# A transformer tower's last expert layer: weights and token numbers travel with the rows, results are added into the output by accumulating scatters

### What is the reference?

```python
def _L1_ffn_ref(x, Wr, Wg, Wu, Wd, Sg, Su, Sd):
    xt = x.reshape(T, H)                                   # T = 1088, H = 256
    scores = jax.nn.softmax(xt @ Wr, axis=-1)              # 8 experts
    topk_w, topk_idx = jax.lax.top_k(scores, 2)
    topk_w = topk_w / (topk_w.sum(axis=-1, keepdims=True) + 1e-20)
    g = jax.nn.silu(jnp.einsum('th,ehd->etd', xt, Wg))     # d = 512
    u = jnp.einsum('th,ehd->etd', xt, Wu)
    out_all = jnp.einsum('etd,edh->eth', g * u, Wd)
    gathered = out_all[topk_idx, tok, :]
    out = jnp.sum(gathered * topk_w[..., None], axis=1).reshape(B, S, H)
    shared = jax.nn.silu(x @ Sg) * (x @ Su) @ Sd
    return out + shared
h = h + _L1_ffn_ref(_layernorm(h), ...)                    # the tower's last line
```

### What was edited?

`route` now writes four marks behind each normalized row (weight difference, second weight, token number, first expert), and the two scatters write rows of 260 numbers. The buffers in DRAM are cleared with a blank row whose token number lies beyond the output, so that rows that hold no token are skipped by the scatter's bounds. In the last stage SyncE stores all of `h_all` at once. All shared tiles come first: the 612 tokens of groups 4 to 9 are cut into five tiles of 122 or 123. ScalarE's copy of a routed tile's result scales each row by its weight, and GpSimd adds every tile into the output by an accumulating DMA, each after the one before has landed. The gathers, the weighing and the table of places are gone.

```diff
 # route, VectorE (main loop)
-                V.tensor_copy(view(picked[:tk], (2 * i + u) * 6, [1, 2]), ixf[u][:tk, :])
-                V.tensor_copy(view(picked[:tk], (2 * i + u) * 6 + 2, [1, 2]), mx8[u][:tk, 0:2])
+                V.tensor_copy(xn_row[u][:tk, FIRST:FIRST + 1], ixf[u][:tk, 0:1])
+                mark(V.tensor_copy(pc[u][:tk, :], mx8[u][:tk, 0:2]))
                 yield
                 dve.wait_ge(counted_rows, nth(i, 0, 1, u))
+                wait()
+                TS(xn_row[u][:, ROW:ROW + 1], xn_row[u][:, ROW:ROW + 1], float(2 * TOK), None, ALU.add)
+                mark(STT(psum[u][:tk, :], pc[u][:tk, 0:1], 1e-20, pc[u][:tk, 1:2], ALU.add, ALU.add))
                 mark(TT(place[u][:tk, :], held[:tk, :], PS[u][:tk, 0, 16:16 + NE1], ALU.add))
                 wait()
+                mark(V.reciprocal(rps[u][:tk, :], psum[u][:tk, :]))
...
+                TT(xn_row[u][:tk, W1:W1 + 1], pc[u][:tk, 1:2], rps[u][:tk, :], ALU.mult)
+                STT(xn_row[u][:tk, DW:DW + 1], pc[u][:tk, 0:1], pc[u][:tk, 1:2], rps[u][:tk, :], ALU.subtract, ALU.mult)
...
-                V.tensor_copy(view(picked[:tk], (2 * i + u) * 6 + 4, [1, 2]), row_f[u][:tk, :])
 # route, GpSimd
                     G.indirect_dma_start(xs_d, bass.IndirectOffsetOnAxis(row_u[u][:tk, j:j + 1], 0),
-                                         xn[u][:tk, :], None).then_inc(scattered[u], 16)
+                                         xn_row[u][:tk, :], None).then_inc(scattered[u], 16)
 # expert_phase
-    TILE = ([("shared", TAIL_TILES + n) for n in range(LEAD_TILES)] + [("routed", j) for j in range(TILES)]
-            + [("shared", g) for g in range(TAIL_TILES + LEAD_TILES, GROUPS)])
+    FIRST_TOK = TAIL_TILES * TOK
+    SHARED = -(-(B * S - FIRST_TOK) // 128)
+    CUTS = [FIRST_TOK + (B * S - FIRST_TOK) * n // SHARED for n in range(SHARED + 1)]
+    TILE = [("shared", n) for n in range(SHARED)] + [("routed", j) for j in range(TILES)]
 # SyncE
+        sp.wait_ge(shared_added, TAIL_TILES)
+        for g in range(GROUPS):
+            sp.dma_start(out_d[g * TOK:g * TOK + rows_of(g), :], h_all[:rows_of(g), g, :]).then_inc(out_stored, 16)
...
-            store(j)
-        for g in range(GROUPS):
-            sp.wait_ge(summed, g + 1)
-            sp.dma_start(out_d[g * TOK:g * TOK + rows_of(g), :], h_all[:rows_of(g), g, :]).then_inc(out_stored, 16)
-        sp.wait_ge(out_stored, GROUPS * 16)
+        for u in UU:
+            sp.wait_ge(y_stored[u], (ALL - u + 1) // 2 * 16)
 # ScalarE
         def copy_y(t):
             j = TILE[t][1]
             act.wait_ge(downed, t + 1)
-            if j >= 2:
-                act.wait_ge(y_stored[j % 2], j // 2 * 16)
-            A(y[j % 2][:], PS[t % 2][:, 0, 256:512], ACT.Copy).then_inc(y_copied, 1)
+            if t >= 2:
+                act.wait_ge(y_stored[t % 2], t // 2 * 16)
+            if routed(t):
+                act.wait_ge(row_marked, j + 1)
+                A(y[t % 2][:], PS[t % 2][:, 0, 256:512], ACT.Copy, scale=weight[:, j:j + 1]).then_inc(y_copied, 1)
+            else:
+                n = tokens_of(j)[1]
+                A(y[t % 2][:n, :], PS[t % 2][:n, 3, 0:E], ACT.Copy).then_inc(y_copied, 1)
 # GpSimd
-        for g in range(GROUPS):
-            n = rows_of(g)
-            for k in (0, 1):
-                at = (2 * g + k) * E
-                G.indirect_dma_start(rows[:n, at:at + E], None, y_d, ...).then_inc(fetched[g // 4], 16)
+        pool.wait_ge(out_stored, GROUPS * 16)
+        for t in range(ALL):
+            j = TILE[t][1]
+            pool.wait_ge(y_copied, t + 1)
+            if t:
+                pool.wait_ge(y_stored[(t - 1) % 2], ((t - 1) // 2 + 1) * 16)
+            if is_shared(t):
+                first, n = tokens_of(j)
+                G.dma_start(out_d[first:first + n, :], y[t % 2][:n, :], accum_op=ALU.add).then_inc(y_stored[t % 2], 16)
+            else:
+                G.indirect_dma_start(out_d, bass.IndirectOffsetOnAxis(row_no[:, j:j + 1], 0), y[t % 2][:], None,
+                                     bounds_check=B * S - 1, oob_is_err=False, compute_op=ALU.add).then_inc(y_stored[t % 2], 16)
 # VectorE, with each routed tile's rows
             V.tensor_copy(xsT[u][:], PS[u][:, 0, 0:256]).then_inc(r_copied, 1)
+            at = slice(j, j + 1)
+            V.tensor_copy(row_no[:, at], x[:, ROW:ROW + 1])
+            link(STT(first[:, at], x[:, FIRST:FIRST + 1], tno[:, at], x[:, DW:DW + 1], ALU.is_equal, ALU.mult))
+            TT(weight[:, at], first[:, at], x[:, W1:W1 + 1], ALU.add).then_inc(row_marked, 1)
...
-            link(add(0))
-            add(1).then_inc(summed, 1)
```

More of the change, by code:

```diff
@@ L46 @@
 QH = SEQS * H1
+MARKS = 4
+DW, W1, ROW, FIRST = range(E, E + MARKS)
 M_PARTS = [range(3 * p, 3 * p + 3) for p in range(CAP // 3)]
@@ L94 @@
 }
-PACKS["route"] = [("turner", 128), ("tri", TOK), ("ones", TOK), ("eight", NE1), ("step_e", NE1),
+PACKS["route"] = [("turner", 128), ("tri", TOK), ("ones", 128), ("row_marks", 3 * MARKS), ("eight", NE1), ("step_e", NE1),
                   ("fills", FULL), ("tile_no", TILES), ("tile_row", TILES)]
@@ L104 @@
 TAIL_TILES = 4
-LEAD_TILES = 2
 AHEAD = 4
@@ L255, in all_groups, with tower_kernel @@
     weave(in_turn(k(1, PAIRS - 1, "back_last"), r(1, PAIRS - 1, "route_last")), placed(at["shared"], shared()))
-def tower_kernel(nc, xp_d, packs_d, masks_d, experts_d, xs_d, y_d, out_d):
+def tower_kernel(nc, xp_d, packs_d, masks_d, experts_d, xs_d, out_d):
     with ExitStack() as ctx, ExitStack() as phase1:
@@ L271, in tower_kernel @@
         h_all = keep("h_all", [128, GROUPS, E])
-        picked = keep("picked", [128, GROUPS * 6])
         held = keep("held", [128, NE1])
+        xn_row = [keep(f"xn_row{u}", [128, E + MARKS]) for u in (0, 1)]
+        row_u = [keep(f"row_u{u}", [128, 2], U32) for u in (0, 1)]
         xT_all = keep("xT_all", [128, KC * GROUPS * TOK])
@@ L292, in tower_kernel @@
         identb = masks[:, 2 * TOK:]
-        zeros = sb("zeros", [128, E])
+        blank = sb("blank_row", [128, E + MARKS])
         wgk = sb("gate_weights", [128, GATES * KC * 128])
@@ L300, in tower_kernel @@
         h = two("h", [128, E])
-        xn = two("xn", [128, E])
+        xn = [t[:, 0:E] for t in xn_row]
         xa = two("xa", [128, E])
@@ L330, in tower_kernel @@
         chose, both, place = two("chose", [128, 2 * NE1]), two("both", [128, NE1]), two("place", [128, NE1])
-        row_f, row_u = two("row_f", [128, 2]), two("row_u", [128, 2], U32)
+        pc, psum, rps = two("pc", [128, 2]), two("psum", [128, 1]), two("rps", [128, 1])
+        row_f = two("row_f", [128, 2])
         U = [pack["area0"], area]
@@ L426, in _ @@
                 sp.dma_start(pack[k], packs_d[k]).then_inc(landed["late"], 16)
-            sp.wait_ge(pool_ready, 1)
+            sp.wait_ge(pool_ready, 3)
             sp.wait_ge(landed["late"], 32)
             for e in range(NE1):
-                sp.dma_start(xs_d[e * REGION:(e + 1) * REGION, :].rearrange("(p n) e -> p n e", p=128),
-                             view(zeros[:], 0, [0, FULL], [1, E])).then_inc(cleared, 16)
+                sp.dma_start(xs_d[e * REGION:(e + 1) * REGION, :].rearrange("(n p) e -> p n e", p=128),
+                             view(blank[:], 0, [0, FULL], [1, E + MARKS])).then_inc(cleared, 16)
+            sp.dma_start(xs_d[NE1 * REGION:, :], blank[:]).then_inc(cleared, 16)
             with sp.Fori(0, PAIRS - 1) as i:
@@ L454, in _ @@
                 load_expert(e).then_inc(w_landed, 16)
-            for u in UU:
-                sp.wait_ge(scattered[u], PAIRS * 32)
         @block.tensor
@@ L773, in route @@
                 mm(PS[u][:tk, 0, 16:16 + NE1], C["tri"][:tk, :tk], both[u][:tk, :], start=True, stop=True)
-                mm(PS[u][:TOK, 0, 24:24 + NE1], C["ones"][:tk, :TOK], both[u][:tk, :], start=True, stop=True).then_inc(counted_rows, 1)
+                mm(PS[u][:, 0, 24:24 + NE1], C["ones"][:tk, :], both[u][:tk, :], start=True, stop=True).then_inc(counted_rows, 1)
             def shared():
@@ L1027, in _ @@
             G.memset(roots[:], -0.5)
-            G.memset(picked[:], 0.0)
             for u in UU:
                 G.memset(xTs[u][:], 0.0)
-            G.memset(zeros[:], 0.0).then_inc(pool_ready, 1)
+            G.memset(blank[:, 0:E], 0.0).then_inc(pool_ready, 1)
             G.memset(held[:], -1.0).then_inc(pool_ready, 1)
+            pool.wait_ge(landed["start"], 32)
+            for n, t in enumerate((blank, *xn_row)):
+                G.tensor_copy(t[:, E:], C["row_marks"][:, n * MARKS:(n + 1) * MARKS]).then_inc(pool_ready, 1)
             for u in UU:
@@ L1037, in _ @@
                 pool.sem_inc(x_kept[u], 1)
-            pool.wait_ge(pool_ready, 2)
+            pool.wait_ge(pool_ready, 5)
             def inverse_root(u, tk, half, value):
@@ L1103, in route @@
                 yield
-                pool.wait_ge(cleared, NE1 * 16)
+                pool.wait_ge(cleared, (NE1 + 1) * 16)
                 pool.wait_ge(placed_rows[u], i + 2)
```

(159 more changed lines are left out.)

### What did one profiled run look like?

The page is one execution under the profiler, slowest core; times in us unless marked ns, Lnnn a source line. Parts: engine busy times, 40 slices in busy tenths (PEclk is TensorE's granted clock), DMA queues, the critical chain, the costliest instruction groups (busy, mean ns, idle before and its releaser), DMA issues. The chain is left out here.

```text
span 979.1 us, 17392 instructions
## 1 busy us (share of the span) xinstructions
PE 835.2 (85%) x6398; PEld 598.3 (61%) x6398; DVE 552.4 (56%) x1626; ACT 361.9 (37%) x1000; POOL 193.5 (20%) x238
## 2 busy tenths in 40 slices
PE   5678988987988987988878989889889599999991
PEld 4446757756756746746747747756557466566690
DVE  1346666575577575576665676673473454444434
ACT  1324414514515415416305425324233145555540
POOL 2001312221222222222212223123122100000035
PEclk9879999999999999999998999998799899999996
DMA  9850000001000000000010000020046021111113
GB/s 377 320 185 17 2 1 11 1 6 38 2 2 10 2 14 29 2 11 2 1 42 1 2 11 2 1 75 2 1 182 280 3 97 49 42 45 44 33 49 105
DMA packets 24966, 51.32 MB, mean 52 GB/s; under 512 B 3936, under 2 KB 20896, under 8 KB 23344
## 3 DMA queue, kind: packets, MB, share of 16 engines
q1 hardware_dynamic: 20896, 44.10, 12.6%
q0 software_dynamic: 3840, 4.49, 1.7%
q10 hardware_dynamic: 144, 1.57, 0.4%
HBM read 34.20 MB, written 15.93 MB: 51 GB/s over the span
## 5 line engine op out<-in xcount | busy, mean ns | idle before, releaser
L1537 PE MATMUL ps<-arena,xsT 128*128 x192 | 90.3, 592 | 0.0
L482 PE MATMUL ps<-arena,xT 128*119 128x256 f32 (+1 forms) x240 | 73.5, 434 | 15.1 <-DVE xT L1215 10.9
L599 PE MATMUL ps<-arena,xT 128*119 128x512 f32 (+1 forms) x160 | 85.6, 663 | 0.3 <-DVE area L1260 0.3
L1043 POOL TENSOR_TENSOR rstd<-ve,roots 119x1 f32<-119x1 f32 (+1 forms) x60 | 35.0, 583 | 254.7 <-DVE ve L1128 254.4
L1207 DVE TENSOR_REDUCE mxh<-ps 119x4 f32<-119x476 f32 (+1 forms) x80 | 45.6, 604 | 34.7 <-PE ps L553 21.6
L846 ACT ACTIVATE xT<-ps 128x238 f32<-128x238 f32 x70 | 25.7, 368 | 99.5 <-PE ps L466 99.5
L883 ACT ACTIVATE area<-ps,mxh 119x119 f32<-119x119 f32 (+1 forms) x160 | 39.8, 355 | 51.9 <-DVE mxh L1207 51.9
L482 PEld LDWEIGHTS ps<-arena,xT 128*119 128x119 f32 (+1 forms) x240 | 41.4, 193 | 27.6 <-DVE xT L1215 13.7
L883 ACT ACTIVATE arena<-ps,mxh 119x119 f32<-119x119 f32 x160 | 42.6, 387 | 36.8 <-DVE mxh L1207 36.8
L1663 POOL DMA_INDIRECT token_rows<-expert_out,posu x20 | 22.5, 1125 | 169.7 <-DMA expert_out<-y 163.9
L1537 PEld LDWEIGHTS ps<-arena,xsT 128*128 128x128 f32 x192 | 34.6, 190 | 24.2 <-issue 23.0
(11 more groups left out here) (326 smaller groups left out, 1856.8 us busy)
## 6 DMA issues: line engine op xcount, KB each, us to landing
arena<-in_experts SPq DMA_DIRECT2D x8, 1536.0 KB, 10.0
expert_rows<-zeros SPq DMA_DIRECT2D x8, 1152.0 KB, 11.8
arena<-in_l SPq DMA_DIRECT2D x1, 3882.0 KB, 27.2
arena<-in_patches SPq DMA_DIRECT2D x10, 357.0 KB, 4.1
xs<-expert_rows SPq DMA_DIRECT2D x24, 128.0 KB, 2.0
expert_out<-y SPq DMA_DIRECT2D x24, 128.0 KB, 1.7
arena<-in_l SPq DMA_DIRECT2D x1, 2789.0 KB, 12.6
arena<-in_l0f SPq DMA_DIRECT2D x1, 2700.0 KB, 18.5
```

Source lines behind the costliest of these rows:

```text
L482: last = mm(PS[u][:tk, bank, 0:n], xT[u][:, (at + c) * TOK:(at + c) * TOK + tk], w[:, c * n:(c + 1) * n], start=(c == 0), stop=(c == KC - 1))
L599: last = mm(PS[u][:tk, 1 + j % 3, :], xT[u][:, c * TOK:c * TOK + tk], C["w_exp0"][:, c * NE0 * E + j * 512:c * NE0 * E + (j + 1) * 512], s ...
L1043: G.tensor_tensor(rstd[u][:tk, :], ve[u][:tk, :], roots[:tk, 0:1], ALU.pow).then_inc(rstd_ready[half], 1)
L1537: last = mm(PS[u][:, 1 + p, :], xsT[u][:, c * 128:(c + 1) * 128], view(arena[:], e_at + (p * KC + c) * FF, [1, FF]), start=(c == 0), stop= ...
```

### How fast was the old version?

| | |
|---|---|
| time, median of 3 runs | 982.64 us (982.58 to 983.41) |
| profiled execution: its time / its span | 980.97 us / 979.1 us |
| TensorE (PE) busy | 835.2 us (85%) |
| VectorE (DVE) busy | 552.4 us (56%) |
| ScalarE (ACT) busy | 361.9 us (37%) |
| GpSimd (POOL) busy | 193.5 us (20%) |
| mean granted TensorE clock, share of full speed | 0.943 |

### What happened to the run time?

The edit saved 2.4% of the run time.

The changed kernel takes 959.6 us (median of four runs; 956.79 us the fastest), against 982.61 us for the kernel before: a ratio of 0.9761, 95% interval 0.9729 to 0.9793. One of the four runs fell in a slower state (1127.71 us at a granted clock of 0.721); ratios are formed without such runs, and without it the median is 959.0 us. On a second chip it was 959.45 against 982.04 us, 0.9781 (0.9748 to 0.9815). The forecast was 965 us, between 956 and 990. The profiled execution took 960.2 us, its span is 958.1 us, 21.0 less than the 979.1 of before.

What follows compares the result with a forecast made beforehand. TensorE was taken to set the last stage's pace, followed by a tail without it. Removing tail and one tile would end the stage near 960 us; with 2 us given back and 3 from span to time: 965 us, range 956 to 990.

Steps and rivals of the forecast that it cites:

- the forecast's first step: Last stage, behind TensorE's last work at 958.42 us: twenty gathers, ten weightings and their stores, ending at 979.1, would go.
- The merge of six shared groups into five tiles: Last stage: one shared tile of about 5.3 us goes, so TensorE would end near 953 us.
- the forecast's main doubt: Last stage: 29 chained accumulates stay hidden up to about 5.7 us each; at 7 us the kernel takes about 1000 us.
- TensorE's end: Last stage: TensorE's last work near 953 us with one tile fewer, before 2 us added for the last routed tile.
- 2 us for the routed tile that now comes last: End of the last stage: no next tile covers this tile's activation chain, so 2 us were added.
- the sum: Last stage: TensorE's end near 953, plus 2 us, a copy of about 0.4 and one scatter, ending near 960 us.
- that term: Last scatter: reading the destination as well may add 1 to 2 us to a plain scatter's 3.3 us landing.
- Two us more were given back: Main loop's four more small VectorE operations per group, and stalls behind shared accumulating stores: 2 us allowed in total.
- The feared bad spread: Shared accumulating stores: their 122 or 123 rows may spread badly over the DMA engines; part of the 2 us given back.

### Why was the prediction right, and where its sum was off?

The main cause of the gain is the tail: twenty gathers, issued by GpSimd one every 1.42 us after all results were stored, ran until 12 us past TensorE's last work, with weighting and stores behind them. The change lets each result go into the output while TensorE computes the next tile. From TensorE's last work to the end it took 20.7 us before and 5.5 after, 15.2 of the 21.0 us by which the span fell. Two experiments bear this out: with the gathers gone but the shared tokens still in six tiles, the last stage was 14.4 us shorter than before, twice; with ten of the twenty gathers left out of the old kernel it was 9.7 us shorter. So the forecast's first step, that the gathers and what follows them ran as a tail without TensorE and would go, is right.

The merge of six shared groups into five tiles was put at 5.3 us, and TensorE's busy time in the last stage fell by 5.4 (172.20 to 166.81). With six tiles put back the last stage grew by 7.3 us, in two traces: about 5.3 for the tile and 2.0 for a fall of the granted clock to 0.50 behind the tile of 17 tokens. These 2 us are not part of the gain, since the old kernel, where that tile stood last, ran it at a clock of 1.00. Nor does the small tile alone explain them: with all shared tiles first in the old kernel, the same matmuls in the same order ran at 1.00. What brought the clock down stays open.

That a chain of 29 accumulates would stay hidden below 5.7 us a link, the forecast's main doubt, was right with room: a link, from one accumulate's issue to the next, takes 4.49 us of a tile's 5.82. With a second accumulate behind every routed one the chain took 8.98 us per tile, and the last stage grew by 74.7 us; twenty tiles with an excess of 3.16 us each make 63 of these.

TensorE's end was forecast near 953, plus 2 us for the routed tile that now comes last, so near 955; it came at 952.63. The 2 us were right: TensorE waits 2.15 us in that tile. What the sum left out is that the change also took away two waits of the kernel before, 3.25 us together: 1.69 us for the first routed rows, which more shared tiles now cover, and 1.56 us behind VectorE's making of the table of places for the gathers, which is gone.

From TensorE's end to the end of the span the sum had 4.7 to 5.7 us, and 5.47 were measured; that is in part luck. The accumulate was to land 1 to 2 us later than the 3.3 us of a plain scatter. No run shows that term: over all routed tiles the accumulating scatters landed in 3.7 us against 3.4 for plain ones in the same kernel, and the last one, whose tile moved next to no bytes, in 2.7. In its place stand two pieces that were not in the sum, 0.8 us from the copy's end to the scatter's issue and some 1.5 us from its landing to the end of the span.

So the sum gave 960 us of span where 958.1 were measured, and the forecast of 965 us of time was 5.4 us too high. 1.9 us of this are the span. Two us more were given back for small VectorE operations in the main loop and for stalls behind the shared tiles' accumulates. Neither shows: the last stage began at 783.67 instead of 782.97 us, within the 781.25 to 785.83 us of eight traces, and the shared accumulates landed in 2.9 us, with TensorE never waiting for them. The feared bad spread of 122 or 123 rows over the DMA engines does not show in that landing either. The last 1.5 us lie in the step from span to time, put at 3 us and measured at 2.1 in the profiled execution, and in the median, 0.6 us below that execution.

The order gains nothing by itself, which the forecast did not say: all shared tiles first, in the old kernel alone, made the last stage 18.9 us longer (1001.1 against 980.81 us for the whole), since the gathers had nothing left to run beside.

The wait of each accumulate for the one before was kept in all runs. The Trainium skill, page "DMA: Bandwidth & Descriptors", section "Rules for kernel authors", states that an accumulating DMA reads its destination and writes it later, and that another write in between is lost unless the earlier semaphore is waited for. No run here tried it without; the runs show that here the wait costs nothing.

### What carries over to other kernels?

A gather stage that starts only when all results are stored can be turned round: let rows carry their weights and targets, and let each tile's result be added in place while the next is computed. Before doing so, compare one link of the serial chain (issue, landing, wake-up) with the time of a tile: here a link of 4.49 us beside a tile of 5.82 cost nothing, and 8.98 us per tile cost the excess on every tile. When forecasting what a change takes away, list the waits of the bottleneck engine in the old stage: those that hang on removed work, or on the old order, go as well (3.25 us here). Compare the stage the change touches rather than whole times where earlier stages scatter by as much as the effect.

### What did the runs show of the hardware?

An accumulating scatter of a tile's rows to DRAM landed in 3.7 us, a plain scatter of the main loop in 3.4, a direct accumulate of 122 or 123 rows in 2.9 (medians). In the chain with doubled accumulates the last links, when the DMA moved next to no bytes, took 3.48 us (1015.62 to 1019.10 to 1022.56 us) against 4.49 us with rows: a scatter that moves next to nothing is cheaper by 1 us but not free.

GpSimd issued the twenty gathers back to back at one per 1.42 us, 1.10 of them busy and 0.30 between.

The granted TensorE clock fell while the engine stayed busy: in the changed kernel with six shared tiles it went from 1.00 to 0.50 (2.4 to 1.2 GHz) behind 32 matmuls of 17 columns, in two traces at the same tile, and came back within some 4 us, for about 2 us of lost time. In the old kernel with the same tile at the same place it stayed at 1.00, so the runs do not show what made it fall.
